# Streaming 64 and 66 columns instead of 128 in the forward Fourier and Legendre products

## The diff under test

The Fourier product had streamed its 64-column table twice, side by side, and only the first 64 of its 128 output columns were read. Now it streams the table once. The Legendre product had streamed 128 columns of its table, of which the 66 of its own order were read. Now it streams these 66. The output places, waits, loads of stationary data and copies are the same.

```diff
@@ longitudes(s, h, n)
-                wide = c_dft[:, :].unsqueeze(1).broadcast_to([128, 2, COMP])
                 for k in range(4):
                     c = 8 * n + 2 * k
                     ins = nc.tensor.matmul(
-                        banks(6 + n % 2, 1)[:, k * 128:(k + 1) * 128].rearrange("p (a k) -> p a k", a=2),
-                        u[h][:, c:c + 2, :].rearrange("p c h -> p (c h)"), wide, start=True, stop=True)
+                        banks(6 + n % 2, 1)[:, k * 128:k * 128 + COMP],
+                        u[h][:, c:c + 2, :].rearrange("p c h -> p (c h)"), c_dft[:, :], start=True, stop=True)
                 ins.then_inc(s_dft, 1)
@@ latitudes(s, n)
                         ins = nc.tensor.matmul(
-                            banks(6 + n % 2, 1)[:, k * 128:(k + 1) * 128],
+                            banks(6 + n % 2, 1)[:, k * 128:k * 128 + 2 * TERMS],
                             dft_out[:, 2 * m:2 * m + 2, :].rearrange("p r c -> p (r c)"),
-                            c_leg[:, at:at + 128], start=(e == 0), stop=(e == 1))
+                            c_leg[:, at:at + 2 * TERMS], start=(e == 0), stop=(e == 1))
```

## The computation

```python
# x: (8, 128, 64, 128) = batch, channel, latitude, longitude; h = _gn(x), a group norm
y  = _ln_ch(h, ln1_g, ln1_b)                              # layer norm over channels
xf = rfft(y, axis=-1) * (2 * pi / 128)                    # longitudes -> orders m
xf = einsum('bckm,mlk->bclm', xf, PCT_FWD)                # latitudes k -> degrees l
yf = einsum('bihw,oihw->bohw', xf[:, :, :32, :32], w_r + 1j * w_i)
y  = irfft(einsum('bclm,mlk->bckm', pad(yf), PCT), n=128)
y  = gelu(y + conv1x1(h, skip_w, skip_b))
z  = conv1x1(gelu(conv1x1(_ln_ch(y, ln2_g, ln2_b), fc1_w, fc1_b)), fc2_w, fc2_b)
out = x + gelu(y + z)
```

## Where the time went without the edit

| | |
|---|---|
| time, median of 3 (lowest, highest) | 1075.45 us (1074.86, 1078.21) |
| profiled execution: time, span | 1076.03 us, 1074.2 us |
| TensorE matmul busy (PE) | 933.6 us, 87% |
| TensorE weight load busy (PEld, overlaps PE) | 684.5 us, 64% |
| VectorE busy (DVE) | 579.5 us, 54% |
| ScalarE busy (ACT) | 505.0 us, 47% |
| GpSimd busy (POOL) | 330.2 us, 31% |
| granted TensorE clock, mean share of full speed | 0.944 |

### Profiler output for the unedited kernel

The page is one execution under the profiler, slowest core; times in us unless marked ns, Lnnn a source line. Parts: engine busy times, 40 slices in busy tenths (PEclk is TensorE's granted clock), DMA queues, the critical chain, the costliest instruction groups (busy, mean ns, idle before and its releaser), DMA issues.

```text
span 1074.2 us, 18506 instructions
## 1 busy us (share of the span) xinstructions
PE 933.6 (87%) x6742; PEld 684.5 (64%) x6742; DVE 579.5 (54%) x1158; ACT 505.0 (47%) x1098; POOL 330.2 (31%) x198
## 2 busy tenths in 40 slices
PE   1599999999656555677999999999999999999994
PEld 1499999999645444455666666666666666665652
DVE  5888887762134232255555555555555555555443
ACT  1798998888212121120343444434434434344543
POOL 2312333330000000000343443544434435444454
PEclk9599999999978687789999999999999999999998
DMA  9443649469496999981132423333324233323312
GB/s 369 170 153 125 191 150 160 140 60 397 145 408 243 404 403 385 398 237 26 40 138 98 158 98 137 118 137 118 137 98 157 98 137 118 137 98 137 142 74 98
DMA packets 63898, 188.89 MB, mean 176 GB/s; under 512 B 21271, under 2 KB 43287, under 8 KB 53527
## 3 DMA queue, kind: packets, MB, share of 16 engines
q1 hardware_dynamic: 63862, 188.42, 50.2%
HBM read 146.20 MB, written 42.21 MB: 175 GB/s over the span
## 4 chain that ended last, share of the span: by engine, by line
issue 38%; PE 18%; POOL 15%; ACT 11%; DMA 10%; DVE 5%; SPq 2%; POOLq 0%; ACTq 0%; DVEq 0%
POOL region_x L410 13%; DMA region_s<-spec_x 8%; ACT region_u L695 6%; PE ps L481 5%; ACT region_d L703 4%; PE ps L537 4%; PE ps L443 2%; PE ps L464 2%; DVE gn_st L832 2%; PE ps L549 2%; POOL l_r L402 1%; SPq L295 1%; DVE region_l L956 1%; DVE ln_st L866 1%; PE ps L590 1%
## 5 line engine op out<-in xcount | busy, mean ns | idle before, releaser
L402 POOL TENSOR_TENSOR l_r<-l_w,minus_half 128x8 f32<-128x8 f32 x64 | 105.4, 1647 | 571.0 <-DVE l_w L1000 570.8
L985 DVE TENSOR_TENSOR region_x<-ps,region_x 128x1024 f32<-128x1024 f32 x64 | 78.4, 1224 | 193.2 <-PE ps L652 193.2
L695 ACT ACTIVATE region_u<-ps,ln_r 128x128 f32<-128x128 f32 x512 | 167.8, 495 | 11.2 <-DVE ln_r L880 11.1
L769 ACT ACTIVATE region_x<-l_r 128x512 f32<-128x512 f32 x64 | 40.2, 629 | 265.6 <-POOL l_r L402 265.6
L410 POOL TENSOR_TENSOR region_x<-region_x,region_u 128x1024 f32<-128x1024 f32 x64 | 150.9, 2358 | 7.9 <-ACT region_x L783 7.9
L615 PEld LDWEIGHTS ps<-c_idft,region_u 128*128 128x128 f32 x512 | 97.3, 190 | 67.8 <-issue 61.2
L612 PE MATMUL ps<-region_u,skip_s 128*128 128x512 f32 x256 | 131.0, 593 | 1.4 <-DVE region_u L979 1.4
L615 PE MATMUL ps<-c_idft,region_u 128*128 128x256 f32 x512 | 131.4, 379 | 0.0
L464 PE MATMUL ps<-c_dft,region_u 128*128 128x128 f32 x1024 | 125.7, 279 | 1.4 <-ACT region_u L695 0.9
L388 POOL TENSOR_SCALAR region_x<-region_x,gn_ab 128x1024 f32<-128x1024 f32 x64 | 75.5, 1196 | 161.6 <-DVE gn_ab L859 161.6
L652 PE MATMUL ps<-region_x,c_fc 128*128 128x512 f32 x256 | 121.1, 595 | 4.4 <-ACT region_x L789 4.4
(11 more groups left out here) (65 smaller groups left out, 1211.5 us busy)
## 6 DMA issues: line engine op xcount, KB each, us to landing
region_x<-in_w_spec SPq DMA_DIRECT2D x14, 4224.0 KB, 15.7
region_x<-in_x SPq DMA_DIRECT2D x32, 1024.0 KB, 4.8
region_u<-in_x SPq DMA_DIRECT2D x32, 1024.0 KB, 5.4
out_dram<-region_x SPq DMA_DIRECT2D x64, 512.0 KB, 2.9
spec_x<-region_s SPq DMA_DIRECT2D x32, 132.0 KB, 4.3
region_u<-in_w_spec SPq DMA_DIRECT2D x1, 4224.0 KB, 13.4
region_s<-spec_x SPq DMA_DIRECT2D x16, 264.0 KB, 11.9
region_d<-spec_y SPq DMA_DIRECT2D x14, 264.0 KB
```

The source lines that it names most:

```text
L402: nc.gpsimd.tensor_tensor(l2_r[i % 2][:, :], l2_w[i % 2][:, :], minus_half[:, :], ALU.pow)\
L695: ins = nc.scalar.activation(u[h][:, :, k * BATCH + t], banks(2 * (k % REGIONS), 2)[:, t * 128:(t + 1) * 128], ACT.Copy, scale=ln_r[k % RE ...
```

## Measured

New time over old: 1.0097, so slower.

The changed kernel takes 1088.63 us against 1076.82 us (medians of 20 executions each). The ratio is 1.0097, with a 95% interval of 1.0076 to 1.0118: about 1% slower, where 1056 us had been forecast. The changed kernel's executions scatter more: 1077.71 to 1102.33 us, where before they lie between 1073.48 and 1079.28 us.

The account below looks back on a forecast made before the run. TensorE looked like the forward stage's bound, with ScalarE on the chain in its Fourier part. Seven samples at 2.7 us each take off 19 us, later stages untouched, giving 1056 us, 1043 to 1071 in 8 of 10 cases.

Parts of the forecast that it names:

- the way to a slower kernel: Forward stage: TensorE, with gaps, gets the lower clock; 36 us a sample instead of 30, about 1115 us; slower 0.09.
- the last sample only loses its gain: Last forward sample: weight transfers hold the DMA engines at 0.97, so its gain is likely swallowed; only seven samples counted.
- a 66-column product goes by in 0.06 us: Legendre part: each instruction falls from 0.112 to an estimated 0.06 us, taking 3.3 us a sample off TensorE.
- the way to no change: Forward stage products: if weight loads cannot go below 0.1 us, nothing changes; within 0.3% had chance 0.11.
- ScalarE leaves room for 2.7 us a sample: Forward stage: ScalarE, busy 85.7 of 95 us, can give back about 3 us of 30 at most; 2.7 us taken.
- ScalarE's beat: Fourier part: ScalarE's copies out of PSUM are on the chain and TensorE keeps pace, so no gain was counted.

## Looking back

### Why the prediction was wrong

**The cause of the slowdown.** In the last sample of the forward stage no transposes stand between the products. With products of 64 and 66 columns alone, TensorE's granted clock fell there from 2.4 to 1.2 GHz, and what was left of the sample took about twice as long. In a traced execution of 1085.46 us, the sample's Fourier and Legendre products took 25.67 and 13.93 us instead of 15.10 and 7.42 us. With the last sample alone made narrow the kernel took 1085.92 us beside 1075.88 us. With the last sample alone put back to 128 columns it took 1074.01 us. So the last sample's columns carry the loss that the traces show. Three of the ten executions with that sample put back were still slow (1084.96 to 1090.42 us), so they need not carry all of it.

**That the clock can turn the result round.** The prediction named a lower clock as the way to a slower kernel, with about 1115 us, and gave a slower kernel a chance of 0.09. That the clock would fall was right; the reason, the place and the size were wrong. It was expected in all samples, once TensorE had gaps. In the samples with transposes the clock stayed at 1.00 (60 to 155 us). It fell where TensorE had hardly any gaps: busy 36.88 of 38 us at a clock of 0.50, with one wait of 0.88 us ahead of the Fourier products and one of 0.69 us ahead of the Legendre products, and the kernel before has the same two (0.87 and 0.69 us) at a clock of 1.00. The price was too low as well: narrow products at the lower clock were put at 0.112 us each, and the 64 Legendre instructions took 13.93 us, 0.218 us each. Being busy in the profile did not keep the clock up; the products before the fall had 64 or 66 columns each, and 128-column products in the same place kept it at 1.00 in every trace.
The Trainium skill, "TensorE: Matmul & The Clock Gate", Part 1, says that the hardware monitor "sets K/N based on how busy the PE has been recently", where K/N is the share of clock pulses that reach TensorE. With the profile's busy time taken for that, the clock should have stayed up here, and it did not; the measurement decides.

**That the last sample only loses its gain.** The prediction took its gain as swallowed by weight transfers and so gave it no cost. This is the step that turned the sign: the sample lost 17.1 us in the traced execution, of which 9.6 us were left in the whole time, 1085.46 against 1075.83 us. The rest are the 3.2 us gained ahead of it and about 4 us less in the later stages, which was not followed up.

**That a 66-column product goes by in 0.06 us.** This failed. After the change 48 Legendre instructions took 5.31 us, 0.111 us each, and 8 Fourier instructions 0.85 us, 0.106 us each. The loads of 128 stationary columns take about that long each and set the pace. With 64 stationary columns and the same 66 streamed, 16 loads took 1.01 us instead of 1.86 us. The prediction had named this as the way to no change, and then set it aside for one row: two averages of two columns that went by in 0.12 us. That row is of the matmuls. The first of the two loads began at 104.11 us, while the products before still ran until 104.38 us. So the distance of two short matmuls does not show what a load costs. The loads' own row shows it:

```profile
104.11 0.30 PEld L450 LDWEIGHTS ps<-gn_mv,c_gavg 128*128 128x128 f32 x2
```

Two loads over 0.30 us, with 0.192 us for one of them, begin 0.30 - 0.192 = 0.11 us apart.
The Trainium skill, "TensorE: Matmul & The Clock Gate", section "LDWEIGHTS (loading the stationary operand)", puts a load at the number of its columns over 1.2, in ns, which is an estimate of 107 ns for 128; this case's traces agree, with 0.106 and 0.111 us from one product to the next.

**That ScalarE leaves room for 2.7 us a sample.** This was mis-sized as well. With the Legendre loads halved, the period went from 29.58 to 28.77 us and then ended on ScalarE's copies. Against 30.10 us before, that is 1.3 us, about half of what was counted, although the loads did go by at the 0.06 us that was counted on. So busy time of 85.7 in 95 us overstated the room. Why the copies cannot close up further was not tested. The change itself gave 0.52 us a sample.

**What was right in part.** The Fourier part did stay on ScalarE's beat. But nothing was counted for it, and that beat itself became shorter: 0.41 of the 0.52 us a sample came from there, and 0.11 us from the Legendre part, for which 2.7 us had been counted. What the change really gains shows with the first and the last sample put back to 128 columns: 1073.58 us beside 1075.88 us, a ratio of 0.9974 (0.9959 to 0.9990).

**What stays open.** With the last sample alone wide, 3 of 10 executions took 1085 to 1090 us; with the first one wide as well, none of 10 took over 1077 us; with the first one alone narrow, none of 12 took over 1080.3 us. No trace shows one of the three; their mean clock, 0.925 to 0.930 against 0.939 to 0.945 in the other seven, says only that they spent longer at the lower clock. Why the clock falls in the Fourier products in some executions and in the Legendre products in others is open too. So is what it is in the shorter products that lets the clock fall: columns alone were varied.

### What to carry to other kernels

Before streaming fewer columns, look at the weight-load rows: where each product loads its own 128 columns, as here, streaming below 128 columns gave 0.001 to 0.008 us an instruction. Find the stretches in which only the shortened products are left, and follow the granted clock there, since a full busy column did not keep it up; 128-column products in that one stretch, with their unread columns, were cheaper here than 64-column ones in most executions. A median over many executions is needed, since the first trace showed 5 us of a loss of 12.

### What the runs showed of the hardware that was not expected

TensorE's clock fell to 1.2 GHz in the middle of back-to-back work, with 36.88 of 38 us busy, and stayed there as long as only 64- and 66-column products followed. With eight 128-column transposes after every 24 narrow products it stayed at 2.4 GHz in the samples before, from 60 to 250 us. Where it fell differed from one execution to the next: within the Legendre products of the last sample (12.69 us instead of 7.42 us) or already within its Fourier products (25.67 us instead of 15.10 us). The traced executions took 1080.75 and 1085.46 us. Whether this is also what sets the two levels some 10 us apart with the last sample alone narrow is not shown, as only the lower level was traced.
